# A Mamba and expert kernel on one core: a third accumulator bank outside the scan, a new slot schedule, and state sums taken for every two groups

## The chip, the cores and the metric

The kernel runs on one core of a Trainium2 chip. Its time is the device time of one execution in microseconds (us). The five engines are called PE (matrix products; PEld is its weight load), DVE (vector), ACT (scalar), POOL (GpSimd) and SP (which here only issues DMAs). They run unsynchronised, each through its own list of instructions in order, and wait for one another on semaphores. An instruction that waits holds up everything behind it on its engine.

## The reference

Eight rows of 1024 steps with 128 features go through a two-directional Mamba block, then every token goes through a top-2-of-8 mixture of experts. Cut to what matters (the backward block is the same on the reversed row):

```python
xp = silu(causal_dw_conv(x @ W_in_x)); z = x @ W_in_z
dt, B, C = split(xp @ W_xproj)
delta = softplus(dt @ W_dt + b_dt)          # 256 channels
dA = exp(delta * A); dBx = delta * B * xp   # 256 channels x 16 states
h = dA * h + dBx                            # over the 1024 steps, in order
y = (sum over states of h * C + xp * D) * silu(z)
mamba = x + y @ W_out + b_out
gated = (gate*value + (1-gate)*fwd + (1-gate)*bwd) / 2
x3 = x + layer_norm(gated)
out = top-2 mixture of 8 experts on x3 (gelu MLP, layer norm), in a second phase
```

## The kernel before

The Mamba phase cuts each row into four units: two blocks of 512 steps in each direction. A unit has 256 x 16 channel-state pairs, and 128 of these stand on the partitions at a time, so it has 32 **groups**. One group is one **slot**; a row is 128 slots and the phase 1024. For slot s:

- PE turns the product `u*B` back from time-major into state-major with four transposes into a PSUM buffer `bb` (`turn_back`, L1082).
- ACT makes `da = exp(delta*A)` (`decay`, L668).
- DVE runs the recurrence `h = da*h + bb` over 512 steps into a ring `hs` of eight slots (`scan`, L887).
- POOL multiplies two slots of `hs` at once with C (`two_groups`, L471), after saving two carries in the even units (L467).
- PE sums over the states with a matmul by a 0/1 matrix into `Y` (`reduce`, L1099).

`uB`, the input of the transposes, is made per round of eight slots by 12 ACT and 4 DVE instructions (`times_b`, L655 and L871). Beside these run the once-per-unit steps of the next unit: the convolution as eight products (L1027), its bias and tanh (L575, L583), `silu_x` (L843), the B, C, dt products (L1045, L1053, L1063), softplus as |x|, relu, exp, `1+e`, `(1+e)-1`, ln on ACT (L614 to L640), the residue of it on POOL (L444), the sum and delta on DVE (L855, L860), `u = delta*x` on POOL (L453), its transposes (L1070), the z products (L1039), and for the unit just finished `gate_y` (L896) and the output product (L1117, L1122, copied by ACT at L676). Once per row come the gated sum (L904 to L910), layer norms and `x3`.

All of this is one schedule written as numbers. Every engine's program runs `step(b, s)` for s = 0, 1, 2, ...; `unit(-40)` is true where a unit starts 40 slots later, `whole(148)` where a row started 148 slots earlier, and within a step the code's order counts. So the numbers set what stands between two scans on each engine. "Slot 7" below is the slot number within a unit, 0 to 31; "step 7" is what an engine's list holds at that number. PE issues the transposes of slot s+2 in step s and ACT the decay of slot s+2.

PSUM has eight banks: four `bb` buffers, two of `Y`, two of `W`, which holds every other product in turn. The transposes of slot n wait for scan n-4 to have freed their buffer. Scan s waits for the transposes and the decay of its slot and for the sums of the slots that held its place in the ring; the sums are taken for four slots at a time, and their signal comes after all four:

```python
dve.wait_ge(reduced.sem, reduced.at(b, (s - HRING) // 4 + 1))
```

The second phase (`experts`) follows when the last row is stored.

## Time and profile before

| what | value |
|---|---|
| time, median of 3 runs | 2792.52 us (2785.96 to 2795.89) |
| the profiled execution's own time | 2794.86 us |
| its span, first to last instruction | 2793.1 us |
| mean granted PE clock | 0.861 of full speed |
| first and last scan start | 73.5 us, 2170.9 us |
| DVE / ACT / PE / POOL busy over the span | 79% / 74% / 73% / 67% |

The page gives busy shares over the whole span, which mixes the Mamba phase (to about 2207 us) with the experts phase. What bounds the former is read from stretches within it: the windows view for one unit in eight pieces of four slots, the waits view for who waited for whom, and the timeline for the single instructions.

### The profile page before, as it was taken

The page shows a single profiled execution, that of the slowest core. Times are in us where ns is not written, and L with a number is a line of the kernel's source. Part 1 is how long each engine was busy: PE and PEld are TensorE (multiplying, and loading weights), DVE is VectorE, ACT ScalarE, POOL GpSimd, SP SyncE. Part 2 cuts the span into 40 slices and gives each one's busy share as a digit, 9 for nine tenths or more (in the row PEclk, how much of TensorE's full clock was granted, in tenths as well). Part 3 has the DMA queues.
Part 4 walks back from the last instruction along what each step waited for, and adds up shares of the span by engine and source line. Part 5 has one row for each costly group of instructions (what it writes and reads, how often), then busy time and mean ns, then how long its engine had stood idle before and what let it go on. Part 6 is the DMA issues. An engine that isn't in the chain of part 4 may idle for free. (4 is left out here: it accounts for less than half of the span.)

```text
span 2793.1 us, 41175 instructions
## 1 busy us (share of the span) xinstructions
PE 2040.5 (73%) x10777; PEld 1215.8 (44%) x10777; DVE 2213.1 (79%) x3360; ACT 2071.8 (74%) x4136; POOL 1876.1 (67%) x1436
## 2 busy tenths in 40 slices
PE   4777787778777877887787778777877524999930
PEld 2433443344344433443344444343444323999920
DVE  3888898989898989898988898888899554555753
ACT  4988898889888988888798889888987111566621
POOL 1677677767776776777677767766777355654776
PEclk8888999888998998899889989988897655999965
DMA  7322222222222222232222222222222335777832
GB/s 247 79 59 54 54 65 62 54 62 69 62 57 63 62 61 65 64 75 66 65 65 62 54 62 62 64 54 61 58 66 56 94 119 187 245 250 238 272 97 64
DMA packets 157573, 256.74 MB, mean 92 GB/s; under 512 B 24348, under 2 KB 66520, under 8 KB 157016
## 3 DMA queue, kind: packets, MB, share of 16 engines
q1 hardware_dynamic: 148888, 225.11, 29.1%
q0 software_dynamic: 8192, 16.79, 2.1%
q10 hardware_dynamic: 256, 12.06, 1.3%
q8 instruction: 101, 1.65, 0.3%
q14 instruction: 136, 1.11, 0.1%
HBM read 199.33 MB, written 66.60 MB: 95 GB/s over the span
## 5 line engine op out<-in xcount | busy, mean ns | idle before, releaser
L471 POOL TENSOR_TENSOR hs<-hs,Crep 128x1024 f32<-128x1024 f32 x512 | 1216.3, 2379 | 240.4 <-DVE hs L887 214.6
L1082 PEld LDWEIGHTS bb<-ident,uB 128*128 128x128 f32 x4096 | 521.5, 154 | 675.1 <-issue 379.6
L668 ACT ACTIVATE da<-Drep,negA 128x512 f32<-128x512 f32 x1024 | 731.4, 714 | 108.2 <-DVE hs L887 101.6
L1082 PE MATMUL bb<-ident,uB 128*128 128x128 f32 x4096 | 694.7, 303 | 109.5 <-DVE hs L887 97.2
L887 DVE TENSOR_TENSOR_SCAN hs<-da,bb 128x512 f32<-128x512 f32 x512 | 610.0, 1207 | 134.2 <-PE Y L1099 90.9
L887 DVE TENSOR_TENSOR_SCAN hs<-da,carry,bb 128x512 f32<-128x512 f32 x512 | 641.2, 1267 | 83.4 <-PE Y L1099 65.7
L655 ACT ACTIVATE uB<-uT,BT 128x256 f32<-128x256 f32 x1536 | 688.1, 497 | 0.0
L871 DVE TENSOR_SCALAR uB<-uT,BT 128x256 f32<-128x256 f32 x512 | 356.5, 697 | 3.1 <-ACT uT L645 3.1
L1099 PE MATMUL Y<-hs,red 128*32 128x512 f32 x2048 | 309.3, 660 | 12.2 <-POOL hs L471 11.8
L1027 PE MATMUL W<-x2T,Wk 128*128 128x512 f32 x512 | 259.2, 612 | 5.7 <-DVE Wk L828 5.0
L1039 PE MATMUL W<-x2T,Wz 128*128 128x512 f32 x128 | 98.2, 861 | 173.9 <-ACT fbT L676 173.9
L444 POOL TENSOR_TENSOR w1p<-ex,w1p 128x512 f32<-128x512 f32 x64 | 95.8, 1497 | 183.5 <-ACT w1p L633 183.5
L1898 PEld LDWEIGHTS Ob<-wbuf,hT 128*128 128x128 f32 x1472 | 192.0, 191 | 16.1 <-ACT hT L1576 0.2
L1898 PE MATMUL Ob<-wbuf,hT 128*128 128x128 f32 x1472 | 193.4, 274 | 0.0
L467 POOL COPY carry<-hs 128x2 f32<-128x2 f32 x256 | 47.6, 186 | 208.2 <-DVE hs L887 208.1
L1888 PE MATMUL Hb<-xhi,w1s 128*128 128x512 f32 x368 | 160.8, 438 | 0.0
L1478 POOL DMA_INDIRECT xg_scratch<-xln,slot x128 | 128.5, 1004 | 43.4 <-issue 36.0
L1045 PE MATMUL W<-xp,Wdbc 128*96 128x512 f32 x128 | 90.7, 799 | 90.5 <-DVE xp L843 90.5
L1504 POOL DMA_INDIRECT ya<-yg_scratch,slot x128 | 128.9, 1007 | 36.9 <-issue 36.9
L1570 ACT ACTIVATE xhi<-Tx 128x512 fp32r<-128x512 f32 x46 | 27.5, 599 | 125.6 <-PE Tx L1874 122.8
L1757 DVE TENSOR_TENSOR Ob<-Ob,wbuf 128x512 f32<-128x512 f32 x46 | 32.1, 698 | 108.8 <-PE Ob L1898 108.8
L1576 ACT ACTIVATE hT<-Hb,wbuf 128x512 f32<-128x512 f32 x184 | 116.3, 683 | 0.0
(192 smaller groups left out, 2876.1 us busy)
## 6 DMA issues: line engine op xcount, KB each, us to landing
Drep<-delta_scratch SPq DMA_DIRECT2D x256, 256.0 KB, 4.6
Crep<-c_scratch SPq DMA_DIRECT2D x512, 64.0 KB, 2.1
w1s<-w1tab_scratch SPq DMA_DIRECT2D x46, 512.0 KB, 4.0
wbuf<-wtab_scratch SPq DMA_DIRECT2D x46, 450.0 KB, 4.7
delta_scratch<-lg SPq DMA_DIRECT2D x64, 256.0 KB, 2.0
xtile<-xg_scratch SPq DMA_DIRECT2D x46, 256.0 KB, 3.0
yg_scratch<-ytile SPq DMA_DIRECT2D x46, 256.0 KB, 2.3
xn<-in_L_attn_x SPq DMA_DIRECT2D x8, 512.0 KB, 6.9
```

Of the source, the lines that this page charges most:

```text
L471: nc.gpsimd.tensor_tensor(h, h, Crep[:, r:r + 1, :].to_broadcast([P, 2, CH]), ALU.mult) \
L655: nc.scalar.activation(uB[:, r % 2, t, :, 32 * n:32 * n + 32], uT[:, u % 2, t, :].rearrange("p (g c) -> p g c", c=32), ACT.Copy, scale=BT[ ...
L668: nc.scalar.activation(da[:, s % DEEP, :], Drep[:, k, :], ACT.Exp, scale=negA[:, at:at + 1]) \
L871: nc.vector.tensor_scalar(uB[:, r % 2, t, :, 32 * n:32 * n + 32], uT[:, u % 2, t, :].rearrange("p (g c) -> p g c", c=32), BT[:, u % 2, t, ...
L887: nc.vector.tensor_tensor_scan(directed(hs[:, s % HRING, :], d), directed(da[:, s % DEEP, :], d), directed(bb[:, s % DEEP, :], d), initial ...
L1027: product = nc.tensor.matmul(W[:, half, :], Wk[:, d, k, P * half:P * half + P], x2T[:, at:at + CH], start=(k == 0), stop=(k == TAPS - 1))
L1082: last = nc.tensor.transpose(bb[:, s % DEEP, P * t:P * t + P], uB[:, r % 2, t, k, :], ident[:, :])
L1099: last = nc.tensor.matmul(Y[32 * q:32 * q + 32, half, :], red[:, :], hs[:, s % HRING, :], start=False, stop=(r == ROUNDS - 1), skip_group_ ...
L1478: nc.gpsimd.indirect_dma_start(out=xg[b], out_offset=bass.IndirectOffsetOnAxis(slot[:, b, k, t:t + 1], 0), in_=xln[:, b, t, :], in_offset= ...
L1504: nc.gpsimd.indirect_dma_start(out=ya[:, c % NF, k, j, :], out_offset=None, in_=yg[b], in_offset=bass.IndirectOffsetOnAxis(slot[:, b, k, t ...
L1888: last = nc.tensor.matmul(Hb[:, n % HB, :], w, xx[:, g % 2, :], start=(m == 0), stop=(m == 2))
L1898: last = nc.tensor.matmul(Ob[:, q, j, :], hT[:, n % HB, P * j:P * j + P], wbuf[:, k, E_W2 + DM * f:E_W2 + DM * f + DM], start=(f == 0 and ...
```

## The change

What it does, part by part:

- **Banks.** One `bb` buffer goes (four to three), and the bank becomes `V`. The small B transposes, the output product, the gate and value products, and the turns of `x2` and of the row's sum use `V`; `W` keeps the convolution, z, dbl, delta and u products. The z product of the second half no longer waits for the output to be copied. Transposes of slot n now wait for scan n-3, but where the buffer order shifts once a row.
- **Sums.** `reduce` handles two slots instead of four (32 x 2 instructions of the same kind and size, each with its signal). The order of groups and quarters stays the same. It now stands ahead of the transposes in its step: step 4+2m for slots 2m and 2m+1, where it stood behind them in step 7+4m for slots 4m to 4m+3.
- **Softplus.** ACT's two passes `1+e` and `(1+e)-1` (L629, L633) become one POOL instruction of 128x1024 that adds 1 and then -1.
- **Turns in halves.** `x2T` and the copy of the row's sum are made in two halves, each in `V`; the sum goes to a buffer of its own, `ts`.
- **Schedule.** Nearly every number moves. DVE's and ACT's `times_b` start one slot earlier (DVE in steps 7 to 10 of each eight instead of 8 to 11). The eight convolution products stand in steps 22 to 25, two per step, instead of 24 to 30 at 1, 2, 1. The row's last steps end at 228 instead of 250, and the tail is 102 slots instead of 124.

```diff
-LAG = 4
+LAG = 3
+SHIFT = GROUPS + 9
+B_BUFFER = [(s + SLOTS) % 3 if s < SHIFT else s % 3 for s in range(SLOTS)]
+def b_buffer(s):
+    own = B_BUFFER[s]
+    return own, max(e for e in range(s - 6, s) if B_BUFFER[e % SLOTS] == own)
-FIRST, LAST = -72, 124
+FIRST, LAST = -72, 102
-    bb = pb("bb", [P, DEEP, CH])
+    bb = pb("bb", [P, 3, CH])
+    V = pb("V", [P, CH])
@@ POOL @@
+        def softplus_back(b, u):
+            pool.wait_ge(exp_ready.sem, exp_ready.at(b, u + 1))
+            pool.wait_ge(delta_ready.sem, delta_ready.at(b, NH * u))
+            nc.gpsimd.tensor_scalar(w1p[:, :, :], ex[:, :, :], 1.0, -1.0, ALU.add, ALU.add).then_inc(back_ready.sem, 1)
+            if at := unit(-22):
+                softplus_back(*at)
@@ ACT @@
-            nc.scalar.activation(w1p[:, :, :], ex[:, :, :], ACT.Identity, bias=ones[:, 0:1]).then_inc(onep_ready.sem, 1)
-            nc.scalar.activation(w1p[:, :, :], w1p[:, :, :], ACT.Identity, bias=ones[:, 1:2]).then_inc(back_ready.sem, 1)
-                    if at := unit(RSLOTS * r - 9 + i):
+                    if at := unit(RSLOTS * r - 10 + i):
@@ DVE @@
-            dve.wait_ge(reduced.sem, reduced.at(b, (s - HRING) // 4 + 1))
+            dve.wait_ge(reduced.sem, reduced.at(b, (s - HRING) // 2 + 1))
-                    if at := unit(RSLOTS * r - 8 + i):
+                    if at := unit(RSLOTS * r - 9 + i):
-                if at := unit(-34 + 3 * half):
+                if at := unit(-36 + 2 * half):
                     silu_x(*at, half)
@@ PE @@
         def product_z(b, u, half):
-            if half == 1:
-                pe.wait_ge(fb_ready.sem, fb_ready.at(b, u - 1))
-            pe.wait_ge(h_ready.sem, h_ready.at(b, s - DEEP + 1))
+            own, before = b_buffer(s)
+            pe.wait_ge(h_ready.sem, h_ready.at(b, before + 1))
-            r, half = divmod(m % RSLOTS, NH)
-            for q in range(4):
-                s = 4 * m + q
-                if q % 2 == 0:
-                    pe.wait_ge(hc_ready.sem, hc_ready.at(b, s // 2 + 1))
+            r, k = divmod(m % (GROUPS // 2), ROUNDS)
+            half = k // 2
+            pe.wait_ge(hc_ready.sem, hc_ready.at(b, m + 1))
+            for i in range(2):
+                s, q = 2 * m + i, 2 * (k % 2) + i
-            for m in range(RSLOTS):
-                if at := unit(LAG + 3 + 4 * m):
-                    reduce(at[0], RSLOTS * at[1] + m)
+            for m in range(GROUPS // 2):
+                if at := unit(LAG + 1 + 2 * m):
+                    reduce(at[0], GROUPS // 2 * at[1] + m)
-                for i, ks in enumerate(((0,), (1, 2), (3,))):
-                    if at := unit(-40 + 4 * half + i):
+                for i in range(2):
+                    if at := unit(-42 + 2 * half + i):
+                        product_x(*at, half, 2 * i)
+                        product_x(*at, half, 2 * i + 1)
```

The first place is PE's list around slots 2 to 8 of a unit. `L1082` (L1080 in the changed kernel) are the transposes, four to a slot, `L1099` (L1097) the sums, `L1089` (L1087) the products of `xp*D`, L1053 and L1063 (L1053 and L1060) the B turns and the dt products. Before:

```order
L1082 MATMUL bb<-ident,uB 128x128 x4
L1089 MATMUL Y<-xp,diagD 128x512
L1099 MATMUL Y<-hs,red 32x512 x4
L1082 MATMUL bb<-ident,uB 128x128 x4
L1053 MATMUL W<-ident,dbl 128x16 x4
L1063 MATMUL W<-dbl,Wdt 128x512
L1082 MATMUL bb<-ident,uB 128x128 x8
L1063 MATMUL W<-dbl,Wdt 128x512
```

And in the changed kernel:

```order
L1087 MATMUL Y<-xp,diagD 128x512
L1097 MATMUL Y<-hs,red 32x512 x2
L1080 MATMUL bb<-ident,uB 128x128 x8
L1060 MATMUL W<-dbl,Wdt 128x512
L1053 MATMUL V<-ident,dbl 128x16 x4
L1097 MATMUL Y<-hs,red 32x512 x2
L1080 MATMUL bb<-ident,uB 128x128 x4
L1060 MATMUL W<-dbl,Wdt 128x512
```

The sums are halved and stand ahead of the transposes of their step, no longer behind transposes and a product, and they come twice as often.

The second place is PE's list at the convolution products (L1027, L1021 in the changed kernel). Before:

```order
L1027 MATMUL W<-x2T,Wk 128x512
L1082 MATMUL bb<-ident,uB 128x128 x4
L1027 MATMUL W<-x2T,Wk 128x512 x2
L1082 MATMUL bb<-ident,uB 128x128 x4
L1027 MATMUL W<-x2T,Wk 128x512
L1082 MATMUL bb<-ident,uB 128x128 x4
L1099 MATMUL Y<-hs,red 32x512 x4
L1082 MATMUL bb<-ident,uB 128x128 x4
```

And in the changed kernel:

```order
L1080 MATMUL bb<-ident,uB 128x128 x4
L1021 MATMUL W<-x2T,Wk 128x512 x2
L1080 MATMUL bb<-ident,uB 128x128 x4
L1021 MATMUL W<-x2T,Wk 128x512 x2
L1097 MATMUL Y<-hs,red 32x512 x2
L1080 MATMUL bb<-ident,uB 128x128 x4
L1021 MATMUL W<-x2T,Wk 128x512 x2
L1080 MATMUL bb<-ident,uB 128x128 x4
```

Four steps in a row now hold two products each, with one slot's transposes between.

The third is POOL's list at softplus (L444 and L461 are the residue, L471 and L488 the products with C, L467 and L484 the carries). Before:

```order
L471 TENSOR_TENSOR hs<-hs,Crep 128x1024
L444 TENSOR_TENSOR w1p<-ex,w1p 128x512
L467 COPY carry<-hs 128x2
L471 TENSOR_TENSOR hs<-hs,Crep 128x1024
L444 TENSOR_TENSOR w1p<-ex,w1p 128x512
```

And in the changed kernel:

```order
L488 TENSOR_TENSOR hs<-hs,Crep 128x1024
L456 TENSOR_SCALAR w1p<-ex 128x1024
L461 TENSOR_TENSOR w1p<-ex,w1p 128x512
L484 COPY carry<-hs 128x2
L488 TENSOR_TENSOR hs<-hs,Crep 128x1024
L461 TENSOR_TENSOR w1p<-ex,w1p 128x512
```

One instruction comes in ahead of the first residue, behind the product with C of slots 8 and 9.

## Rows read from the trace of the kernel before

**Rows 1.** The page: busy time of the engines.
```profile
PE 2040.5 (73%) x10777; PEld 1215.8 (44%) x10777; DVE 2213.1 (79%) x3360; ACT 2071.8 (74%) x4136; POOL 1876.1 (67%) x1436
```

**Rows 2.** Windows: columns; one steady row; experts phase.
```profile
core 0: us, PE busy (x) PEld busy (x) DVE busy (x) ACT busy (x) POOL busy (x), PEclk, DMA share, GB/s
1129.08:1394.69 265.61, 208.12 (x1040) 110.42 (x1040) 234.81 (x276) 229.38 (x427) 189.20 (x127) 0.88 0.25 62
2210.00:2793.00 583.00, 361.99 (x2408) 332.60 (x2408) 323.13 (x1121) 224.14 (x697) 357.24 (x419) 0.77 0.58 187
```

**Rows 3.** Waits: engine, line waited, releaser, us in total, times, longest.
```profile
DVE hs L887 <- PE Y L1099: 156.6, 84, 3.7
DVE hs L887 <- issue: 50.6, 52, 2.1
PE W L1039 <- ACT fbT L676: 173.9, 30, 7.2
```

**Rows 4.** Windows of one unit, four slots each, slots 0 to 31.
```profile
1129.08:1140.14 11.06, 8.26 (x32) 4.62 (x33) 6.96 (x10) 8.50 (x18) 5.97 (x5) 0.69 0.11 32
1140.14:1147.00 6.86, 6.86 (x39) 3.55 (x38) 5.15 (x5) 5.12 (x11) 4.00 (x4) 1.00 0.00 1
1147.00:1155.33 8.33, 6.89 (x42) 4.11 (x42) 8.06 (x9) 8.30 (x13) 3.65 (x3) 1.00 0.13 33
1155.33:1165.88 10.55, 6.56 (x26) 3.58 (x26) 8.53 (x8) 10.52 (x18) 8.96 (x7) 0.68 0.13 50
1165.88:1174.66 8.78, 5.74 (x34) 3.52 (x34) 8.78 (x10) 8.39 (x19) 8.28 (x8) 0.81 0.12 31
1174.66:1181.22 6.56, 6.56 (x33) 3.40 (x33) 6.49 (x9) 5.91 (x13) 6.32 (x6) 1.00 0.00 0
1181.22:1188.05 6.83, 6.83 (x34) 3.37 (x33) 6.83 (x10) 6.83 (x16) 3.77 (x3) 1.00 0.73 163
1188.05:1193.23 5.18, 5.18 (x29) 2.63 (x29) 5.18 (x9) 4.47 (x10) 5.02 (x4) 1.00 0.62 138
```

**Rows 5.** Timelines of PE and DVE, slots 3 to 5: start us, us, instruction.
```profile
1137.96 1.02 PE L1089 MATMUL Y<-xp,diagD 128*128 128x512 f32 x2
1138.91 1.07 PE L1099 MATMUL Y<-hs,red 128*32 128x512 f32 x8
...
1140.14 2.33 DVE L887 TENSOR_TENSOR_SCAN hs<-da,bb 128x512 f32<-128x512 f32 x2 [3.09 <-PE Y L1099]
```

**Rows 6.** Groups: busy, mean ns of one, idle before.
```profile
L629 ACT ACTIVATE w1p<-ex,ones 128x1024 f32<-128x1024 f32 x32 | 36.3, 1134 | 0.0
L444 POOL TENSOR_TENSOR w1p<-ex,w1p 128x512 f32<-128x512 f32 x64 | 95.8, 1497 | 183.5 <-ACT w1p L633 183.5
L471 POOL TENSOR_TENSOR hs<-hs,Crep 128x1024 f32<-128x1024 f32 x512 | 1216.3, 2379 | 240.4 <-DVE hs L887 214.6 <-POOL carry L467 2.1
```

**Rows 7.** Group of line L871, and its durations ns min/median/max.
```profile
L871 DVE TENSOR_SCALAR uB<-uT,BT 128x256 f32<-128x256 f32 x512 | 356.5, 697 | 3.1 <-ACT uT L645 3.1
...
L871 DVE TENSOR_SCALAR uB<-uT,BT x512: 317/328/2408, 65.8 to 2156.8; 128x256 f32<-128x256 f32 x171
```

**Rows 8.** Timelines of DVE and of POOL, slots 24 to 28.
```profile
1182.59 1.22 DVE L887 TENSOR_TENSOR_SCAN hs<-da,bb 128x512 f32<-128x512 f32 x1
1183.72 0.33 DVE L871 TENSOR_SCALAR uB<-uT,BT 128x256 f32<-128x256 f32 x1
1183.96 1.22 DVE L887 TENSOR_TENSOR_SCAN hs<-da,bb 128x512 f32<-128x512 f32 x1
1185.09 1.66 DVE L871 TENSOR_SCALAR uB<-uT,BT 128x256 f32<-128x256 f32 x1
...
1184.24 2.37 POOL L471 TENSOR_TENSOR hs<-hs,Crep 128x1024 f32<-128x1024 f32 x1
```

**Rows 9.** Timeline of PE, convolution products in slots 24 and 25.
```profile
1181.74 0.60 PE L1082 MATMUL bb<-ident,uB 128*128 128x128 f32 x4
1182.18 1.88 PE L1027 MATMUL W<-x2T,Wk 128*128 128x512 f32 x4
```

More of the change, by code:

```diff
@@ L499, in step @@
             for c in range(NCH):
-                if (row := whole(147 + GROUPS * c)) is not None:
+                if (row := whole(143 + GROUPS * c)) is not None:
                     sum_directions(row, c)
@@ L503, in step @@
                 rstds_in(row)
-            if (row := whole(223)) is not None:
+            if (row := whole(197)) is not None:
                 rstds_gated(row)
@@ L961, in step @@
             for c in range(NCH):
-                if (row := whole(151 + GROUPS * c)) is not None:
+                if (row := whole(149 + GROUPS * c)) is not None:
                     gated_sum(row, c)
@@ L972, in step @@
                 aggregate_in(row)
-            if (row := whole(222)) is not None:
+            if (row := whole(196)) is not None:
                 aggregate_gated(row)
-            if (row := whole(240)) is not None:
+            if (row := whole(211)) is not None:
                 make_x3(row)
@@ L1183, in step @@
                 for k in range(2):
[L1184 removed]
+                    if (row := whole(143 + GROUPS * c + 4 * k)) is not None:
                         products_gated(row, c, k, inside)
[L1186 to L1189 removed]
+                if (row := whole(-49 + 4 * c)) is not None:
+                    turn_x2(row, c)
+                if (row := whole(185 + 4 * c)) is not None:
+                    turn_sum(row, c)
         pe.wait_ge(made["prep_dve"].sem, 4)
[L1192 removed]
+        for s in range(FIRST, -42):
             step(0, s, False, True)
@@ L1195, in _ @@
         pe.wait_ge(made["half_made"].sem, 10)
-        for s in range(-40, SLOTS):
+        for s in range(-42, SLOTS):
             step(0, s, False, True)
```

262 lines of the change are left out of this document (114 added, 148 removed).

## The prediction

> **What bounds the kernel now.** I read the page's busy line first [rows 1]: no engine is over 79%, but that averages two phases. The experts phase from 2210 us on is 583.00 us [rows 2] and its code is untouched, so it cancels. A steady row of the Mamba phase, from slot 0 of one row to slot 0 of the next, takes 265.61 us [rows 2]: 66.4 us for each of its four units, 2.07 us for a slot. In it DVE is busy 234.81 us (88%), ACT 229.38 (86%), PE 208.12, POOL 189.20 [rows 2]. Two engines near 90% in a chain that couples them every slot: what is left is 30.8 us of DVE idle a row, 7.7 a unit, and the engines' own work.
>
> The waits view says what the recurrence on DVE waited for [rows 3]: the sums on PE, 156.6 us in 84 waits, and 50.6 us put down to nothing. The first is 156.6/32 = 4.9 us a unit. The windows of one unit [rows 4] place it: slots 0 to 3 take 11.06 us with DVE busy 6.96, slots 4 to 7 take 6.86 with 5.15. In slots 12 to 15 it is another thing: ACT is busy 10.52 of 10.55 us, DVE 8.53. In slots 24 to 27 DVE, ACT and PE are all busy for the whole 6.83 us.
>
> The timelines show the mechanism of the wait [rows 5]. At slot 3 PE issues the `xp*D` product, then the sums of four slots, ready only after 1.07 us; DVE stands 3.09 us until these are out, though the place in the ring that it needs was ready for summing several slots before. It is an ordering wait, not a lack of ring.
>
> **The change part by part**, per unit, in the order of the size of the answer.
>
> *Sums by two and ahead of the transposes.* Scan 8 now needs the sums of slots 0 and 1, which stand in PE's step 4, four steps ahead of it; before, it needed all of 0 to 3 in step 7, one ahead. The same instructions are issued, so PE's work stays. I take the whole 4.9 us as gone. What is late next is the transposes (three buffers) and POOL: PE's step s now waits for POOL's product of slots s-4 and s-3, which POOL can start when scan s-3 is done. That product is 2.379 us [rows 6] against four slots of 2.07, 8.3 us, so it has nearly 6 us of slack; POOL's burst around softplus is weighed below.
>
> *Softplus off ACT.* ACT loses two passes of 1.134 us, 2.27 us in all [rows 6] (the second is of the same shape), in slots 9 and 10. The time of slots 12 to 15 is ACT's (10.52 of 10.55 us) [rows 4], so it should come out there, up to DVE's own work: over slots 4 to 15 ACT is busy 5.12 + 8.30 + 10.52 = 23.94 us and DVE 5.15 + 8.06 + 8.53 = 21.74. The gap between them is 2.2 us and part of it fills with port waits (next), so I take 1.5. POOL gets an instruction that this trace doesn't show. The nearest rows: its 128x1024 product with two inputs, 2.379 us, as the upper end, and the ACT pass of the same shape, 1.13 us, as the lower [rows 6]. I take 2.38. It costs nothing in time: before its first residue POOL now idles 183.5/32 = 5.7 us a unit waiting for ACT's second pass [rows 6], and that wait is for work that POOL now does itself. If the cover were gone it would cost its 2.4 us, a unit, at the sums.
>
> *Z product without the wait for the output copy.* PE idles 173.9/32 = 5.4 us a unit there [rows 3], but ACT has no idle in that stretch, so this alone gives nothing. It pays for the lost buffer: PE needn't run four slots ahead to live through the wait. I take 0.
>
> *`times_b` one slot earlier.* This one costs. DVE's 16 instructions a unit take 328 ns at the median but up to 2408 [rows 7]. The timelines show why [rows 8]: after the even slot's scan POOL's product has started (1184.24 for 2.37 us), and the DVE instruction lasts 1.66 us, that is till POOL ends; after an odd slot's scan it is first and takes 0.33. Before, each eight slots had these instructions after slots 0, 1, 2, 3: two even ones, of which the first was often free, since DVE had just waited at the ring and POOL had finished. Now they follow slots 7, 0, 1, 2 with no ring wait ahead, so slots 0 and 2 both meet POOL. At 1.66 - 0.33 = 1.33 us each, that is up to four more collisions, 5.3 us; none more at the lower end. In slots 8 to 11 and 16 to 19 ACT or POOL leads and the time is partly there anyway; I count two, 2.7 us.
>
> The Trainium skill has this as a rule (SBUF — State Buffer, Who interferes with whom): VectorE's tensor_scalar in a two-port mode and any GpSimd instruction take a shared port pair as an exclusive lock, and the later one is blocked for the whole of the other. The trace agrees (317 to 2408 ns) [rows 7]. Read strictly, it speaks against this change, as every wait of DVE that is removed moves the even slots' instruction into POOL's product; that is the second rival below.
>
> *Convolution products at two per step.* Two products take 1.88 us and a slot's transposes 0.60, with about 0.5 for each two sums [rows 9, 5]. In PE's steps 22 to 25 that is 4 x 1.88 + 4 x 0.5 + 2 x 0.5 = 10.5 us. DVE's work in those slots is some 1.4 a slot with one small instruction (1183.96 - 1182.59) [rows 8], so 5.5; PE has two slots of lead, 2.7; what is over is 2.3 us, less the port collisions of slots 24 and 26 which it swallows (1.3 at least). Net +1.0. Both ends: 0 (this stretch is already 6.83 + 6.56 us for eight slots and all engines are full) and 4.
>
> *Turns in halves, `ts`, halves of the row's sum.* A few ACT copies per row in two halves of the same length: two fixed starts a row, under 1 us over the whole; and the tail has fewer slots but the same chain. 0.
>
> Sum per unit: -4.9 - 1.5 + 2.7 + 1.0 = -2.7 us. Times 32 units: -86 us. Against the profiled execution's 2794.86 us that is 2709; that execution is within 0.1% of the median, 2792.52, so I say 2709.
>
> **The rivals.**
>
> *DVE to the limit.* Collisions don't rise because POOL, relieved of its idle, keeps another rhythm, and the burst is hidden: -4.9 - 2.2 + 1.3 + 0.3 = -5.5, so 2795 - 176 = 2620; the near end of it, -4, gives 2667. For it: DVE idles 7.7 us a unit. Against: it would need DVE busy near all the time, and ACT is only just below.
>
> *Ring waits become port waits.* All four collisions come: -4.9 - 1.5 + 5.3 + 1.0 = 0, 2792 to 2797. For it: the collision itself [rows 8], and that DVE's useful work doesn't shrink at all with this change. Against: in half of the rounds DVE is not what leads.
>
> *Slower: the short lead.* With three buffers the transposes of slot n wait for scan n-3, so PE may be two scans ahead, not three. PE's bursts (steps 5 to 7 with B turns and dt products, 9 to 11 with output and z products, 22 to 25) then open DVE gaps at each. With products 2.0 us a pair where the clock is below full (granted clock 0.69 and 0.68 in two of the eight pieces) [rows 4], the burst of 22 to 25 is 11.3 and leaves 11.3 - 5.5 - 2.7 = 3.1; the other two, some 6 to 6.5 us of PE for three slots each, leave 6.2 - 4.2 = 2 each less what of the lead is left. 3.1 + 2 + 1.5 = 6.6 in place of 1.0: -4.9 - 1.5 + 2.7 + 6.6 = +2.9 a unit, 93 us, 2888; half of that extra gives about 2798. It decides from the point where the burst terms together pass 3.7 us a unit. For it: PE is busy all of slots 4 to 7 and 20 to 31 [rows 4]. Against: PE's idle of 5.4 us a unit at the z product goes, and it is what had put PE behind.
>
> That the change doesn't do what it says, the wait for sums only moving into the transposes queued behind them, is the same as the short lead in its effect and is counted there.
>
> **How the numbers follow.** Forecast 0.50; DVE to the limit 0.18; port waits 0.18; short lead 0.14. The forecast's own range is -1.5 to -3.9 a unit, 2670 to 2747. To leave out no more than 2 in 10 the range goes to 2645 below (half of the first rival) and to 2800 above (all of the port rival and the start of the slower one). 0.3% is 8.4 us, about what a measurement of this kernel can tell from no change. The port rival spreads evenly around zero with a width of 1 us a unit (32 us), so 0.06 of its 0.18 is faster, 0.07 same, 0.05 slower. The slower one leaves 0.01 within the bound. Faster 0.50 + 0.18 + 0.06 = 0.74, same 0.08, slower 0.18.
>
> **What would show it.** In the profile after: the recurrence's wait for the sums under 20 us in total, and ACT's two softplus lines gone with ACT near 220 us a row: first two steps right. The mean of DVE's `uB` instructions, now 0.70 us [rows 7], at 0.85 means two more collisions a unit, at 1.0 the port rival. A new wait of the recurrence for the transposes `bb`, longest at slots 25 to 28, sizes the burst: 32 us in total is my +1.0, over 100 us the slower rival. POOL waiting for ACT before the softplus instruction should be under 60 us, or the cover wasn't there. The new POOL instruction over 2.9 us would make my bound wrong. A steady row of 255 us is the forecast; 265 none, 245 the first rival.

## The result, and the profile after

The changed kernel takes 2821.91 us (median of four runs, 2815.37 to 2822.88), the kernel before, on the same chip, 2789.24 (2784.83 to 2795.89). The ratio is 1.0106, with a 95% interval of 1.0083 to 1.0128: slower by about 1.1%, where 2709 us and a range of 2645 to 2800 were forecast. The prediction was wrong in sign.

The profiled execution took 2815.37 us, with a span of 2813.6, against 2793.1 of the kernel before. The page's busy line, to be read beside [rows 1]:

```profile
PE 2201.9 (78%) x10777; PEld 1182.9 (42%) x10777; DVE 2272.5 (81%) x3360; ACT 2011.1 (71%) x4088; POOL 1996.5 (71%) x1468
```

ACT lost 60.7 us, of 72.6 that its two passes took. PE gained 161.4 us with the same 10777 instructions, though its mean granted clock is higher (0.915 against 0.861). DVE gained 59.4 us with the same 3360. Two engines do the same work for longer: this is what has to be explained.

The waits view (engine and line waiting, releaser, us in total, times, longest) of the changed kernel; L885 is the recurrence, L1080 the transposes, L1097 the sums, L488 POOL's product:

```profile
PEld Y L1097 <- POOL hs L488: 232.6, 247, 3.0
...
DVE hs L885 <- PE bb L1080: 113.6, 109, 3.8
PE Y L1097 <- POOL hs L488: 107.1, 128, 2.7
...
POOL w1p L456 <- ACT ex L642: 53.1, 22, 40.5
DVE hs L885 <- issue: 51.4, 54, 1.9
```

The recurrence's wait for the sums [rows 3] is gone to the last row. In its place it waits 113.6 us for the transposes, and PE, ahead of the sums, waits 232.6 + 107.1 = 340 us for POOL. The same waits before:

```profile
PEld Y L1099 <- POOL hs L471: 46.3, 59, 2.2
PE Y L1099 <- POOL hs L471: 11.8, 10, 1.3
```

Those were 58 us; in both kernels most of the engine's wait shows at its weight loads (PEld). The groups (busy us, mean ns of one, then idle before it) of the changed kernel that answer to [rows 6, 7], with the sums on PE and the three other DVE groups that moved:

```profile
L1097 PE MATMUL Y<-hs,red 128*32 128x512 f32 x2048 | 569.7, 636 | 132.9 <-POOL hs L488 107.1 <-issue 25.8
L869 DVE TENSOR_SCALAR uB<-uT,BT 128x256 f32<-128x256 f32 x512 | 396.1, 774 | 3.1 <-ACT uT L655 3.1
L858 DVE TENSOR_TENSOR lg<-lg,w1p 128x512 f32<-128x512 f32 x64 | 93.4, 1461 | 3.8 <-POOL w1p L461 2.9
L927 DVE TENSOR_SCALAR ts<-ts,mvG,rsG 128x128 f32<-128x128 f32 x64 | 64.2, 1047 | 2.2 <-POOL rsG L506 2.2
L456 POOL TENSOR_SCALAR w1p<-ex 128x1024 f32<-128x1024 f32 x32 | 116.4, 3637 | 53.2 <-ACT ex L642 53.1
```

And before, for those not shown in [rows 6, 7]:

```profile
L1099 PE MATMUL Y<-hs,red 128*32 128x512 f32 x2048 | 309.3, 660 | 12.2 <-POOL hs L471 11.8
L860 DVE TENSOR_TENSOR lg<-lg,w1p 128x512 f32<-128x512 f32 x64 | 114.3, 1787 | 1.4 <-POOL w1p L444 1.3
L930 DVE TENSOR_SCALAR tok<-tok,mvG,rsG 128x128 f32<-128x128 f32 x64 | 22.2, 391 | 2.2 <-POOL rsG L489 2.2
```

The sums row is worth a second look. The mean of one instruction hardly moved (660 to 636 ns) while the busy time went from 309.3 to 569.7 us. Instructions that overlap count once in the busy time; their mean doesn't show it.

The ledger of DVE, in us over the span, comes out of these rows: wait for the sums -156.6, wait for the transposes 7.3 to 113.6 (+106.3), `uB` +39.6, normalisation +42.0, delta (L858) -20.9. Three small ones belong to it: the wait ahead of the edge product 8.9 to 26.9 (+18.0), the row's addition 16.2 to 9.6 (-6.6), and the wait put down to nothing (+0.8). Together +22.6, against a span that grew by 20.5.

By place, the windows of one unit (span, then busy of PE, PEld, DVE, ACT and POOL, granted clock, DMA share, GB/s), four slots each, as in [rows 4], behind the whole row as in [rows 2]:

```profile
1138.86:1407.96 269.10, 228.07 (x1040) 105.62 (x1040) 240.19 (x276) 222.40 (x422) 204.64 (x131) 0.96 0.26 62
1138.86:1149.01 10.15, 6.56 (x25) 3.17 (x26) 6.03 (x8) 5.84 (x12) 4.44 (x5) 0.66 0.22 49
1149.01:1155.93 6.92, 6.92 (x36) 3.36 (x35) 5.87 (x6) 4.90 (x11) 5.59 (x5) 1.00 0.02 6
1155.93:1165.72 9.79, 9.79 (x47) 4.83 (x47) 7.01 (x8) 9.76 (x17) 7.41 (x4) 1.00 0.10 28
1165.72:1175.73 10.01, 8.11 (x37) 3.05 (x36) 8.84 (x10) 9.98 (x18) 9.77 (x8) 1.00 0.14 52
1175.73:1182.20 6.47, 4.05 (x29) 2.74 (x29) 6.47 (x8) 6.47 (x15) 6.31 (x7) 1.00 0.12 32
1182.20:1189.06 6.86, 6.50 (x28) 2.67 (x27) 6.79 (x10) 5.24 (x12) 6.49 (x5) 1.00 0.04 12
1189.06:1198.98 9.92, 9.92 (x41) 4.43 (x40) 7.90 (x11) 7.85 (x18) 6.79 (x6) 1.00 0.42 95
1198.98:1204.89 5.91, 5.52 (x31) 2.42 (x31) 5.91 (x7) 5.91 (x13) 3.43 (x3) 1.00 0.49 116
```

In slots 8 to 11 and 24 to 27 PE is busy for the whole 9.79 and 9.92 us and DVE idles some 2 to 3 us in each. ACT is busy for all of slots 8 to 15 as well, 9.76 + 9.98 of 9.79 + 10.01 us, and it was so before, 8.30 + 10.52 of 8.33 + 10.55 [rows 4]. The mean over the 24 units of the six rows between the first and the last, from the starts of the recurrences, is steadier than one unit (us per four slots, and the sum; e3 and e8 are two of the experiments below):

| slots | 0-3 | 4-7 | 8-11 | 12-15 | 16-19 | 20-23 | 24-27 | 28-31 | unit |
|---|---|---|---|---|---|---|---|---|---|
| before | 11.02 | 6.90 | 9.11 | 11.21 | 7.94 | 6.26 | 7.53 | 6.49 | 66.45 |
| after | 9.07 | 6.60 | 10.32 | 11.39 | 7.32 | 6.39 | 9.53 | 6.71 | 67.33 |
| e3 | 9.88 | 7.28 | 8.88 | 11.06 | 8.12 | 6.54 | 7.29 | 6.74 | 65.78 |
| e8 | 9.20 | 7.28 | 8.74 | 11.17 | 7.32 | 6.60 | 6.84 | 6.69 | 63.85 |

Slots 0 to 3 gained 1.95 us. Slots 8 to 11 gave back 1.21 and slots 24 to 27 gave back 2.00.

The timeline of PE in slots 24 and 25 (start, us, instruction) of the changed kernel shows the cause of its longer work:

```profile
1191.77 1.05 PE L1097 MATMUL Y<-hs,red 128*32 128x512 f32 x4
1192.75 0.66 PE L1080 MATMUL bb<-ident,uB 128*128 128x128 f32 x4
```

The sums of two slots, four instructions, take 1.05 us; before, the sums of four slots, eight instructions, took 1.07 [rows 5]. Each sum has 32 output rows in a column quarter of its own (`Y[32*q:32*q+32]`), and four quarters at a time take as long as two. That is 1.05 - 1.07/2 = 0.5 us more for every two slots, 16 times a unit: 8 us, and the group grew by (569.7 - 309.3)/32 = 8.1. The Trainium skill (TensorE: Matmul & The Clock Gate, Part 3: Packing small matmuls) says that matmuls which fill only a part of the array, as these with 32 output rows do, run concurrently when each has its own position in it. The trace agrees: four quarters take 1.07 us and two take 1.05, so with fewer at a time less is shared.

### The profile page after: what moved, and what is told of

It reads as the page before. It is cut to its first block and busy times, and to the rows that moved or that the text cites. A ratio compares the mean times of both kernels' runs of the same rounds, so it can differ in the third digit from the quotient of the medians.

```text
span 2813.6 us, 41510 instructions
## 1 busy us (share of the span) xinstructions
PE 2201.9 (78%) x10777; PEld 1182.9 (42%) x10777; DVE 2272.5 (81%) x3360; ACT 2011.1 (71%) x4088; POOL 1996.5 (71%) x1468
## 5 line engine op out<-in xcount | busy, mean ns | idle before, releaser
L488 POOL TENSOR_TENSOR hs<-hs,Crep 128x1024 f32<-128x1024 f32 x512 | 1214.7, 2375 | 241.8 <-DVE hs L885 219.1
L1080 PE MATMUL bb<-ident,uB 128*128 128x128 f32 x4096 | 649.7, 291 | 196.9 <-DVE hs L885 193.5
L1080 PEld LDWEIGHTS bb<-ident,uB 128*128 128x128 f32 x4096 | 459.8, 145 | 780.7 <-DVE hs L885 511.7
L885 DVE TENSOR_TENSOR_SCAN hs<-da,carry,bb 128x512 f32<-128x512 f32 x512 | 640.0, 1266 | 95.5 <-PE bb L1080 62.3
L1097 PE MATMUL Y<-hs,red 128*32 128x512 f32 x2048 | 569.7, 636 | 132.9 <-POOL hs L488 107.1
L885 DVE TENSOR_TENSOR_SCAN hs<-da,bb 128x512 f32<-128x512 f32 x512 | 608.4, 1206 | 71.1 <-PE bb L1080 51.3
L869 DVE TENSOR_SCALAR uB<-uT,BT 128x256 f32<-128x256 f32 x512 | 396.1, 774 | 3.1 <-ACT uT L655 3.1
L1021 PE MATMUL W<-x2T,Wk 128*128 128x512 f32 x512 | 244.4, 602 | 5.3 <-DVE Wk L826 5.3
L1097 PEld LDWEIGHTS Y<-hs,red 128*32 128x32 f32 x2048 | 75.1, 109 | 388.4 <-POOL hs L488 232.6
L484 POOL COPY carry<-hs 128x2 f32<-128x2 f32 x256 | 57.2, 223 | 238.3 <-DVE hs L885 238.3
L456 POOL TENSOR_SCALAR w1p<-ex 128x1024 f32<-128x1024 f32 x32 | 116.4, 3637 | 53.2 <-ACT ex L642 53.1
L1021 PEld LDWEIGHTS W<-x2T,Wk 128*128 128x128 f32 x512 | 89.4, 194 | 72.6 <-issue 66.9
L593 ACT ACTIVATE W<-W,cbias 128x512 f32<-128x512 f32 x64 | 42.4, 662 | 106.6 <-PE W L1021 106.6
```

Of the source, the lines that this page charges most:

```text
L488: nc.gpsimd.tensor_tensor(h, h, Crep[:, r:r + 1, :].to_broadcast([P, 2, CH]), ALU.mult) \
L869: nc.vector.tensor_scalar(uB[:, r % 2, t, :, 32 * n:32 * n + 32], uT[:, u % 2, t, :].rearrange("p (g c) -> p g c", c=32), BT[:, u % 2, t, ...
L885: nc.vector.tensor_tensor_scan(directed(hs[:, s % HRING, :], d), directed(da[:, s % DEEP, :], d), directed(bb[:, b_buffer(s)[0], :], d), i ...
L1021: product = nc.tensor.matmul(W[:, half, :], Wk[:, d, k, P * half:P * half + P], x2T[:, at:at + CH], start=(k == 0), stop=(k == TAPS - 1))
L1080: last = nc.tensor.transpose(bb[:, own, P * t:P * t + P], uB[:, r % 2, t, k, :], ident[:, :])
L1097: last = nc.tensor.matmul(Y[32 * q:32 * q + 32, half, :], red[:, :], hs[:, s % HRING, :], start=False, stop=(r == ROUNDS - 1), skip_group_ ...
```

## The experiments

In short: e1 and e2 take the sums by two out and put them in alone, e3 does the third bank's other half alone (three `bb` buffers), e4, e6, e7 and e9 move one thing in the schedule, e5 and e10 the softplus, e8 and e11 take the block by POOL off `uB`, e12 joins two repairs, and e13 to e15 remove `uB`'s arithmetic to see what port waits hold. Letters of theories in a quoted expectation hold for that text. Each ratio is against runs of the kernel before on the same chip, with its 95% interval, about 6 us to either side. The kernel before took 2789 us beside the changed kernel and 2794 to 2796 beside the experiments, so by the ratios an experiment stands up to 6 us further below the changed kernel than the plain differences given here.

**e1: the changed kernel with sums of four**, at the head of step 6+4m.

```diff
-                if at := unit(LAG + 1 + 2 * m):
-                    reduce(at[0], GROUPS // 2 * at[1] + m)
+                if at := unit(LAG + 3 + 4 * m):
+                    reduce(at[0], RSLOTS * at[1] + m)
```

> The changed kernel with one thing undone: the sums are taken for four slots at a time again (all four column quarters together), at the head of PE's step 6+4m. Bank, schedule and softplus stay as changed. Theory A (two quarters at a time cost PE as much as four: 1.05 us for two slots against 1.07 us for four, so 8 us of PE a unit more): PE's busy time of the sums falls from 570 to about 310 us, the recurrence's wait for the transposes from 114 to under 50 us, and the time from 2822 to 2730 to 2760 us. Theory B (the third buffer's lost lead is what holds the recurrence): the wait for the transposes stays over 90 us and the time within 15 us of 2822. Theory C (PE waits for POOL's product ahead of the transposes): as the sums come half as often but stand ahead of the transposes with the same slack, about half of the wait goes, 2790 to 2805.

Measured: 2797.77 us, ratio 1.0008 (0.9987 to 1.0029), 24 us below the changed kernel.

```profile
L1096 PE MATMUL Y<-hs,red 128*32 128x512 f32 x2048 | 333.1, 728 | 125.5 <-POOL hs L488 125.0
L869 DVE TENSOR_SCALAR uB<-uT,BT 128x256 f32<-128x256 f32 x512 | 423.7, 828 | 3.1 <-ACT uT L655 3.1
```

PE got its 237 us back, so the width of the packing is the cause of PE's growth. The time got 24 of them: DVE's `uB` grew by 28 us more, and 304 us of waiting for POOL ahead of the sums stayed, as did 101.6 us of the recurrence's wait for the transposes. So theory A had the cause of PE's growth and missed the gain (2730 to 2760) and the wait (under 50 us). The time lies in theory C's range, but the wait for POOL fell by a tenth and not by half.

**e2: the kernel before with sums by two alone**, at the head of step 4+2m, four buffers kept.

```diff
-                if at := unit(LAG + 3 + 4 * m):
-                    reduce(at[0], RSLOTS * at[1] + m)
+                if at := unit(4 + 2 * m):
+                    reduce(at[0], GROUPS // 2 * at[1] + m)
```

> The kernel before with only the sums changed: for every two slots, two quarters at a time, at the head of PE's step 4+2m; four transposes buffers, old schedule, softplus on ACT. Theory A: the wait for the sums (157 us) goes, but PE, busy 208 of 265.6 us a row, gets 32 us more and becomes what holds the recurrence: waits for the transposes of 150 us or more, time 2800 to 2880. Theory B: with four buffers the removed 157 us are a gain: 2690 to 2740. Theory C: between, 2760 to 2790.

Measured: 2813.8 us, ratio 1.0068 (1.0047 to 1.0089). The waits of this kernel:

```profile
PEld Y L1099 <- POOL hs L471: 217.4, 180, 6.1
...
PE Y L1099 <- POOL hs L471: 154.6, 129, 5.8
DVE hs L887 <- PE bb L1082: 101.3, 81, 4.8
```

The wait for the sums is gone here too, but for 3.2 us, and the same two waits stand in its place, with four buffers and the old schedule. The time is in theory A's range, the wait for the transposes, 101.3 us, below the 150 that it had set. The repair of the ring is a loss by itself: neither the three buffers nor the new numbers are needed for it. If the narrow sums cost here what they cost in e1, 24 us, then of 157 us of removed wait some 6 were left as a gain (2796 + 24 - 2814, an estimate).

**e3: the kernel before with three `bb` buffers**, in the new order, and nothing else.

```diff
-    bb = pb("bb", [P, DEEP, CH])
+    bb = pb("bb", [P, 3, CH])
-            pe.wait_ge(h_ready.sem, h_ready.at(b, s - DEEP + 1))
+            own, before = b_buffer(s)
+            pe.wait_ge(h_ready.sem, h_ready.at(b, before + 1))
```

> The kernel before with only the transposes' buffers cut from four to three (same waits otherwise, the freed bank unused). Theory A: the lead isn't what matters, 2795 to 2820. Theory B: each of PE's bursts opens a gap and the 5.4 us wait at the z product isn't bridged any more: 2880 or more.

Measured: 2779.98 us, ratio 0.9944 (0.9923 to 0.9965). Both theories missed, on the same side: one buffer less makes the old schedule 0.6% faster. The wait for the sums is 170.1 us in 131 waits, and `uB` took 329.0 us against 356.5 [rows 7]. The short lead, the prediction's slower rival, is refuted as the effect of the buffers alone in the old schedule; the changed kernel was not run with four. Why fewer buffers help is open; PE running less far ahead goes with more and shorter waits, which is seen, but that this is the reason isn't shown.

**e4: the changed kernel with each two sums one step later**, step 5+2m.

```diff
-                if at := unit(LAG + 1 + 2 * m):
+                if at := unit(LAG + 2 + 2 * m):
```

> The changed kernel with the sums by two one step later (PE's step 5+2m), so POOL has one slot (2 us) more before PE waits for it. Theory A: PE's work is what holds, 2815 to 2830, with the wait for POOL smaller and the wait for the transposes about the same. Theory C: PE's waits for POOL (397 us in all) fall by half and the time to 2780 to 2800.

Measured: 2798.22 us, ratio 1.0015 (1.0001 to 1.0028), 24 us below the changed kernel with the packing still at two.

```profile
PEld Y L1097 <- POOL hs L488: 43.9, 66, 2.5
...
DVE hs L885 <- PE bb L1080: 59.1, 74, 1.4
```

PE's wait for POOL fell from 340 to 60 us (the 397 of the expectation should read 340), the recurrence's for the transposes from 113.6 to 59.1. Theory C holds, A doesn't. About half of the transposes' lateness came of their being queued behind sums that wait for POOL; the other half stayed. DVE's busy time rose from 2272.5 to 2313.3 us: of 54 us of wait that went, 41 came back as longer instructions.

**e5: the changed kernel with softplus on ACT**, its two passes as before.

```diff
-            nc.gpsimd.tensor_scalar(w1p[:, :, :], ex[:, :, :], 1.0, -1.0, ALU.add, ALU.add).then_inc(back_ready.sem, 1)
+            nc.scalar.activation(w1p[:, :, :], ex[:, :, :], ACT.Identity, bias=ones[:, 0:1]).then_inc(onep_ready.sem, 1)
+            nc.scalar.activation(w1p[:, :, :], w1p[:, :, :], ACT.Identity, bias=ones[:, 1:2]).then_inc(back_ready.sem, 1)
```

> The changed kernel with softplus's two passes back on ACT at their old places (ln behind the first) and off POOL, whose new instruction measured 3.64 us against the 2.38 that I had taken. Theory P (POOL's instruction delays the products with C, for which PE then waits ahead of the transposes, and blocks DVE): waits for POOL fall by 60 us or more and the time to 2795 to 2810. Rival: ACT's 2.27 us a unit come back as waits of the same size, 2820 to 2860.

Measured: 2893.45 us, ratio 1.0364 (1.0345 to 1.0383), above both ranges. Softplus on POOL is worth 71 us in the new schedule, 2.2 a unit, in spite of its 3.64 us. Slots 12 to 15 take 13.03 us on the mean, against 11.39, and slots 8 to 11 take 10.96 against 10.32: it is where the prediction looked for it. The windows of slots 8 to 11 and 12 to 15 in one unit of this kernel:

```profile
1194.71:1205.54 10.83, 10.83 (x50) 5.08 (x51) 7.02 (x9) 10.80 (x18) 3.98 (x3) 1.00 0.07 26
1205.54:1216.59 11.05, 7.76 (x27) 3.80 (x24) 8.85 (x10) 11.02 (x19) 9.56 (x7) 0.69 0.13 47
```

ACT is busy for all of it, 21.82 of 21.88 us. Two passes of 1.134 us put onto ACT, 2.27 us, made these eight slots 2.28 us longer on the mean (21.71 to 23.99): in the changed kernel ACT's work is what they take.

**e6 and e7: two placings of the changed kernel on DVE.** e6 moves the normalisation by one slot, e7 puts `times_b` back to where it stood.

```diff
-                if (row := whole(201 + 2 * k)) is not None:
+                if (row := whole(202 + 2 * k)) is not None:
```

```diff
-                    if at := unit(RSLOTS * r - 9 + i):
+                    if at := unit(RSLOTS * r - 8 + i):
```

> The changed kernel with the eight normalising instructions of a row moved by one slot, behind scans of even slots. Now they stand behind odd ones, each second of them meets POOL's product, and they take 1047 ns in the mean against 391 before. Theory D (port waits): the mean falls to under 600 ns and the time by 15 to 35 us, to 2787 to 2807. Rival (DVE has that time to spare): within 6 us of 2822.

> The changed kernel with DVE's uB instructions back behind slots 0 to 3 of each eight. Theory D as I predicted it (the placing behind slots 7, 0, 1, 2 costs two more collisions a unit): their sum falls from 396 to 330 to 360 us, the time by 20 to 50 us. Rival (both placings have two even slots, the number of collisions is set by whether DVE had to wait before): sum and time within 10 us.

Measured: 2822.82 us, ratio 1.0104 (1.0087 to 1.0121), and 2821.27 us, 1.0082 (1.0059 to 1.0105). The normalisation's mean fell from 1047 to 836 ns, and `uB` from 396.1 to 369.1 us while the wait for the transposes rose from 113.6 to 154.3. No time came of either: theory D missed the time twice, and both rivals had it. The profiled execution of e7 was its longest (2835.18 us), so a part of the longer wait may be this execution's. What an instruction saved at one place was waited for at another.

**e8: e3, with `uB` made by an instruction that POOL doesn't block.** In place of the one-input multiplication DVE multiplies and adds a zero that is read from PSUM.

```diff
+    nought = pb("nought", [P, 2])
-            nc.vector.tensor_scalar(uB[...], uT[...], BT[...], None, ALU.mult)
+            nc.vector.scalar_tensor_tensor(uB[...], uT[...], BT[...],
+                nought[:, 0:1].rearrange("p (g c) -> p g c", c=1).to_broadcast([P, 8, 32]), ALU.mult, ALU.add)
```

> The kernel before with three transposes buffers and, in place of DVE's tensor_scalar for uB, a scalar_tensor_tensor of the same size that adds a zero from the freed PSUM bank, so that one input lies in PSUM. Compared with e3 (2780, uB sum 329 us, up to 2.4 us each). Theory D: no instruction of this group is blocked by POOL any more, each takes 0.35 to 0.5 us and never over 0.7, sum 180 to 250 us, time 2700 to 2750. Rival (port waits fill time that DVE has anyway): sum falls, time within 10 us of 2780.

Measured: 2714.04 us, ratio 0.9707 (0.969 to 0.9723), 66 us below e3, as theory D had it. Of the 97 us that `uB` lost (329.0 to 232.3) 24 came back as wait for the sums (170.1 to 194.0). The durations of the instruction (ns, least, median, most), and behind them its group in the view of lines:

```profile
L883 DVE SCALAR_TENSOR_TENSOR uB<-uT,BT,nought x512: 443/455/482, 65.8 to 2082.7; 128x256 f32<-128x256 f32 x171
```

```profile
L883 DVE SCALAR_TENSOR_TENSOR uB<-uT,BT,nought 128x256 f32<-128x256 f32 x512 | 232.3, 454 | 3.1 <-ACT uT L656 3.1
```

It is slower than the free case of the old one (317) and never longer than 482 ns, where the old one went to 2408 [rows 7]. The Trainium skill (SBUF — State Buffer, Who interferes with whom) names the condition: a VectorE instruction with at most one input from SBUF, outside the two-port modes, leaves the shared ports alone. The trace agrees in all 512 instances. e8 and e11 are the only experiments with the full computation that are over 2% faster than the kernel before (e3 and e10 are by 0.6 and 1.1%), and they have nothing of the new schedule.

**e9: the changed kernel with the convolution products spread** over steps 20 to 25 as 1, 1, 2, 2, 1, 1.

```diff
-                for i in range(2):
-                    if at := unit(-42 + 2 * half + i):
-                        product_x(*at, half, 2 * i)
-                        product_x(*at, half, 2 * i + 1)
+                for k in range(TAPS):
+                    if at := unit(-44 + 2 * half + k):
+                        product_x(*at, half, k)
```

> The changed kernel with only the convolution products moved: steps 20 to 25 at 1, 1, 2, 2, 1, 1 (half 0 from step 20, half 1 from step 22) instead of 22 to 25 at two each. In the changed kernel slots 24 to 27 take 9.56 us in the mean against 7.53 before. Theory B' (the burst opens a gap on DVE, as PE's lead is two slots): that stretch falls to about 7.7 to 8.3 us and the time by 40 to 60 us, to 2760 to 2780. Rival (ACT's and DVE's order there, not PE's burst): within 10 us of 2822.

Measured: 2811.76 us, ratio 1.0053 (1.0035 to 1.0071), 10 us below the changed kernel. Slots 24 to 27 went from 9.53 to 8.63 us, 29 us over the 32 units, and 19 of these were given back elsewhere. The burst does open a gap, but less than theory B' had, and the gain is at the edge of the rival's range.

**e10 and e11: e3 and e8 with softplus on POOL**, by the reverse of e5's edit.

```diff
-            nc.scalar.activation(w1p[:, :, :], ex[:, :, :], ACT.Identity, bias=ones[:, 0:1]).then_inc(onep_ready.sem, 1)
-            nc.scalar.activation(w1p[:, :, :], w1p[:, :, :], ACT.Identity, bias=ones[:, 1:2]).then_inc(back_ready.sem, 1)
+            nc.gpsimd.tensor_scalar(w1p[:, :, :], ex[:, :, :], 1.0, -1.0, ALU.add, ALU.add).then_inc(back_ready.sem, 1)
```

> The kernel before with three buffers and with softplus's two ACT passes as one POOL instruction. In the changed kernel that swap was worth 71 us (e5). Theory S (it is worth that much in the old schedule too, so the new schedule costs what it brings): 2780 - 71 = 2709, range 2700 to 2730. Rival (the new schedule makes ACT fuller in slots 12 to 15, so the swap is worth more there than in the old one): 2740 to 2770.

> e8 (three buffers, uB instructions on DVE that POOL can't block) with softplus on POOL as well. Theory S: another 50 to 70 us off e8's 2714, 2645 to 2665. Rival: the two gains overlap, 2690 to 2715.

Measured: 2766.3 us, ratio 0.989 (0.9862 to 0.9918), and 2716.77 us, 0.9713 (0.9697 to 0.973). Softplus on POOL is worth 14 us on e3 and nothing on e8: theory S missed twice, e10 is in its rival's range and e11 2 us above its own. The 71 us of e5 belong to the new schedule. There ACT stays busy for 21.16 of the 21.71 us of slots 8 to 15 with the passes gone; in e10 the same slots shrank by 0.64 us only (19.94 to 19.30) and ACT has idle in them (18.64 us busy), so something else came next.

**e12: both repairs of PE in the changed kernel**, sums of four (e1) and the spread (e9).

```diff
-                if at := unit(LAG + 1 + 2 * m):
+                if at := unit(LAG + 3 + 4 * m):
-                    if at := unit(-42 + 2 * half + i):
+                    if at := unit(-44 + 2 * half + k):
```

> The changed kernel with both repairs, the spread convolution products and the sums of four slots at a time. If PE's time for the sums and its burst are separate causes, their gains add: 24 us (e1) and what e9 gives, 2735 to 2755. If they are one cause, PE's lead used up in the same stretch, no more than the better of the two, 2765 to 2780.

Measured: 2788.18 us, ratio 0.9971 (0.995 to 0.9992), 34 us below the changed kernel: e1's 24 and e9's 10, which add within the noise, though the time is above both expected ranges, since e9 had given less than they assume. Slots 24 to 27 are back at 7.55 us (before 7.53), 8.35 with the sums of four alone (e1) and 8.63 with the spread alone (e9).

e3, e10, e12 and the changed kernel make a chain from the one kernel to the other. By their ratios: three buffers -0.6%, softplus on POOL -0.5%, the new schedule with four sums and spread products +0.8%, sums by two and two products per step +1.35%. These are -16, -15, +23 and +38 us of 2790. The third link holds more than the numbers: the bank `V`, the z product without its wait, the turns in halves and the sums ahead of the transposes come with it, and no run takes them apart. In another order the links have other sizes, as e5 and e10 show.

**e13 to e15: `uB` filled with zeros**, in e10, in e12 and in the changed kernel. A quarter of the `u*B` products is left out with it, so these are measurements and no versions.

```diff
-            nc.vector.tensor_scalar(uB[...], uT[...], BT[...], None, ALU.mult).then_inc(ubd_ready.sem, 1)
+            nc.vector.memset(uB[...], 0.0).then_inc(ubd_ready.sem, 1)
```

> The kernel of e10 (old schedule, three buffers, softplus on POOL, 2766 us) with DVE's 512 uB instructions replaced by a memset of the same region: a quarter of the product u*B is left out and is zero. The pair of e14. Theory D' (port waits): e11 did the same with an instruction of 0.45 us and gave 2717; a memset that isn't blocked and takes 0.2 to 0.4 us gives 2680 to 2715. If a memset is blocked by POOL as well, 2755 to 2775.

> The kernel of e12 (new schedule, third bank, sums of four, spread products, 2788 us) with the same memset for DVE's uB instructions (a quarter of u*B left out). Theory D' (with the ring wait gone, what the recurrence doesn't idle it waits at POOL's port: uB 418 us here against 322 in e10): the gain is larger than from e10 to e13, by 20 us or more, and the kernel comes to or below e13, 2640 to 2690. Rival (PE's lead or order in the new schedule holds it): it gains less than the old one did and stays above e13, 2720 or more, with the wait for the transposes over 150 us.

> The changed kernel as it is, with the same memset (a quarter of u*B left out). Theory A (PE is what holds, as the sums by two cost it 260 us more): the gain is small, 10 to 40 us, to 2780 to 2812, and the wait for the transposes grows from 114 us by 100 or more. Rival (port waits hold it): a gain of 90 us or more, to 2730 or below.

| | with `uB` | filled | difference |
|---|---|---|---|
| old schedule, 3 buffers, POOL softplus | 2766.3 (e10) | 2675.96 (e13), ratio 0.958 (0.9547 to 0.9613) | -90 |
| new schedule, sums of four, spread | 2788.18 (e12) | 2665.59 (e14), ratio 0.9556 (0.9519 to 0.9594) | -123 |
| the changed kernel | 2821.91 | 2705.03 (e15), ratio 0.9684 (0.9655 to 0.9714) | -117 |

e13 came 4 us below its range, e14 inside its own, with a gain 32 us larger than from e10 to e13.

e15's instruction (ns, least, median, most), and then its waits:

```profile
L869 DVE MEMSET uB<- x512: 272/272/272, 65.0 to 2066.5; 128x256 f32 x171
```

```profile
PEld Y L1095 <- POOL hs L488: 226.2, 227, 2.8
DVE hs L883 <- PE bb L1078: 202.0, 182, 4.1
```

Every fill takes 272 ns, also beside POOL. Three things follow. In the old schedule `uB`'s arithmetic costs 90 us and in the new one 123: the new schedule is 22 us slower with it and no slower without (10 us less, with intervals that overlap), so its loss to the old one lies in `uB`'s time beside POOL. In the changed kernel theory A expected little (PE's narrow sums should have held the time), and 117 us went: the rival held. None of it came in slots 8 to 15, which take 21.73 us in e15 and 21.71 in the changed kernel. And the wait for the transposes rose from 113.6 to 202.0 as `uB` went from 396.1 to 139.3 us: of 257 us taken off DVE 88 turned into this wait, so there PE and POOL do come next. Sums by two with the burst cost 39 us without the port waits (2705.03 - 2665.59) and 34 with them: that part doesn't depend on the port.

## Why the prediction was wrong

By its own steps, per unit (a unit is 1/32 of the Mamba phase). Forecast were -2.7 us, measured +1.0 (33 us over 32 units). Two steps carry most of the difference, both in the part on the sums: PE's work, which was put at nothing and cost 0.8, and the ring wait, which was put at -4.9 and gave next to nothing (e2). The second weighs more: with the first undone (e1) the time is still 2797.77 us, 89 above the forecast.

- **"The same instructions are issued, so PE's work stays."** It didn't. The count stayed, the time went from 309.3 to 569.7 us, 8.1 a unit, since two column quarters take 1.05 us as four do. The term stood at 0. In time it cost 24 us, 0.8 a unit (e1), most of the 34 us of e12. The question to ask was which of the instructions run beside each other.
- **"I take the whole 4.9 us as gone."** The wait did go (156.6 to 0), and slots 0 to 3 got 1.95 us faster. But 106.3 us of 156.6 came back as the wait for the transposes, and slots 8 to 15 got 1.39 us longer. Taking a wait whole as a gain needs that nothing else comes within 4.9 us. I looked at POOL and at the short lead, and not at ACT. e2 shows the edit alone at +0.7%.
- **ACT in slots 8 to 15**, which the softplus term has and the ring wait's doesn't. It was full there before [rows 4], and when DVE no longer stands at the ring in slots 0 to 3, ACT does less in them and has more left for later. The means of the 24 units show it:

| | slots 0-3, ACT busy | slots 8-15, all | slots 8-15, ACT busy |
|---|---|---|---|
| before | 8.37 | 20.32 | 20.26 |
| e2, old schedule, no ring wait | 7.36 | 22.64 | 22.58 |
| the changed kernel | 6.43 | 21.71 | 21.16 |
| e1, sums of four | 6.04 | 21.72 | 21.37 |
| e5, softplus on ACT | 6.48 | 23.99 | 23.44 |

In e2 nothing on ACT was moved, and still 2.3 us of its work came into slots 8 to 15, while slots 0 to 3 gained 3.2. So the change took 2.27 us off ACT in slots 8 to 15 and that stretch still didn't shrink. That ACT sets its length is shown by e5; that the vanished ring wait is what fills it again is read from e2's trace, and in the changed kernel the new numbers can have a part in it. What e2 gave back besides is in slots 28 to 31, 6.49 to 9.52 us, 2.8 of them as wait for the transposes.

- **"It has nearly 6 us of slack"** (POOL ahead of the sums). Wrong: PE's wait for POOL went from 58 to 340 us, and shifting the sums one step gave 24 us (e4). The 8.3 us that I set against the product run to the point where DVE needs the transposes, so they are PE's lead, of which the burst term spends 2.7 a second time; and the sums and the transposes, 1.05 and 0.66 us, have to fit in them as well. I also took POOL's product as starting when its scan ends. POOL also has its carries, residues and the 3.64 us instruction in its list, and it is busy 204.64 of 269.10 us; that these are what made it late is the likely reading, and no run took them out one by one.
- **Softplus: -1.5.** Right in sign and in place: -2.2 in the new schedule (e5), where all of it counts as ACT is full, and only -0.4 in the old (e10). Its instruction measured 3.637 us, beyond the 2.38 that I had named as the upper end and the 2.9 that would make the bound wrong. The cover was there: POOL's wait for ACT went from 183.5 [rows 6] to 53.1 us, under the 60 I had named.
- **`times_b` one slot earlier: +2.7 by collisions.** The mean went from 697 to 774 ns, not to 850: +1.2 a unit. e7 takes 27 of the 39.6 us back with the place, so the place is most of the growth, but no time came of it. What I overlooked is another instruction of the same kind: the normalisation, 391 to 1047 ns, +1.3 a unit. Together +2.5, a sum that agrees by luck.
- **Convolution burst: +1.0.** The stretch grew by 2.00 us, and spreading gave back 0.9 there and 0.3 in the unit (e9). The burst term alone is near 0.3; the rest of the stretch is the sums (1.2 us with e1, all of it with e12). The recurrence's wait for the transposes is longest there, as I had said: 1.8 of 4.3 us a unit in slots 24 to 27.
- **Z product without the wait: 0.** The wait of 173.9 us [rows 3] is gone (what is left of PE's waits for that copy, ahead of a product in `V`, is 0.8 us in all), and as far as the other terms let it be read, nothing came of it.
- **Scale.** The sum took gains whole (-4.9) and costs as small. In the traces the unit is +0.9 us (66.45 to 67.33) against -2.7.

Of the rivals, "ring waits become port waits" holds in part: `uB` and the normalisation grew by 82 us and delta shrank by 21. Its 2792 to 2797 is 25 to 30 us too low, about the price of the narrow sums, and that it is no further off is partly luck, as the larger return was the wait for the transposes, 106 us. The short lead gave the right sign, and the wait for `bb` that it names is there with 113.6 us, over the 100 I had set for it. Its cause is refuted for the old schedule: e3 shows no loss by three buffers, and e2 has the wait with four. But the sentence counted under it, that the wait for the sums only moves into the transposes queued behind them, is what e2 and e4 show, for about half of that wait. It needed a price of its own, and it doesn't hang on the number of buffers. The Trainium skill's rule on the shared port (SBUF — State Buffer, Who interferes with whom) did speak against the change, and I gave its strict reading 0.18. e8 and e15 show how much hung on it: 66 us in one kernel, 117 in the other, of which some 23 are the shorter instruction itself (512 times 317 - 272 ns, an estimate).

Not settled: why three buffers help (e3), what the other half of the wait for the transposes comes from (59.1 us in e4), and how the 23 us of the new schedule divide between its parts.

## What to carry to other kernels

Before counting a batch of small matmuls by instructions, look which of them run side by side: splitting a batch of four column quarters into two halves nearly doubled its time on the engine. A wait that vanishes was here an upper bound of the gain and not the gain, and the engine that is full in a later stretch of the same cycle is the first to look at; where an engine's instructions last several times longer when they meet another engine, time saved ahead of them flows into them, and taking the meeting away (e8, -2.4% against e3) was worth more than any placing around it. Where an instruction is queued behind one that waits for a third engine, look at that engine's whole list of work, not at the one producer.

## What the runs showed of the hardware

- Sums with 32 output rows and 512 columns in float32: 1.05 us for two slots in two quarters, 1.07 us for four slots in four; 569.7 against 309.3 us for the same 2048 instructions.
- POOL's two additions of a constant in one instruction on 128x1024 take 3.63 us, more than its product of two tensors of the same shape, 2.38 us [rows 6]. The durations (ns, least, median, most) of the changed kernel's:

```profile
L456 POOL TENSOR_SCALAR w1p<-ex x32: 3627/3631/3682, 53.6 to 2098.4; 128x1024 f32<-128x1024 f32 x32
```

- DVE's multiplication by a column (128x256) lasts 0.32 to 2.4 us beside POOL. The same result by multiplication and addition with a zero from PSUM lasts 0.44 to 0.48, and a fill 0.272, in all 512 instances.
- The granted clock rose from 0.861 to 0.915 in a kernel whose PE is busier. It was 1.00 in seven of the eight pieces of the unit shown, against five in [rows 4], and the kernel was slower all the same.
